# Context weights held still and two tiles of turned probabilities streamed, in a two-layer gated cross-attention kernel

## The edit

The 12 context chunks of a batch element are now the weights, and the turned probabilities of two tiles (256 columns) move. The result is already channels x rows, so the transposes of outputs and their buffer go. The reciprocal sums are then needed along the columns: ScalarE's queue stores those of a pair to DRAM (128 x 2 floats) and reads them back broadcast to 128 partitions, and VectorE multiplies both tiles at once, in place in PSUM. High parts of a pair are multiplied in the first step (24 matmuls), low parts in the second (12). A pair that straddles two batch elements is two sets of 128 columns. The scores go five tiles ahead (four before), turned tiles are in two pair buffers (a ring of three tiles before), other work uses the bank that the pair at hand does not. W1 and W2 lie in one tensor so that pair buffers fit; three semaphores are merged and two late weight loads change places.

```diff
-LEAD = 4
+LEAD = 5
 RING = 3
+TURNS = 4
...
-CT_LOAD, CX_LOAD = (-1, 0, 1), (4, 5, 6)
-CT_LOW, CX_LOW = (-1, 0, 1), (3, 4, 5)
+CT_LOAD, CX_LOAD = (-1, 0, 1), (5, 6, 7)
+CT_LOW, CX_LOW = (-2, -1, 0), (3, 4, 5)
...
-        turned = [v.bitcast(BF16).rearrange("p (a c r) -> p a c r", a=2, r=P) for v in
-                  (W1_flat[:, 2048:2048 + 2 * HALF_ROW], W2_flat[:, 0:2 * HALF_ROW], W2_flat[:, 2 * HALF_ROW:4 * HALF_ROW])]
+        turned_pair = [W[:, first:first + 2 * step].bitcast(BF16).rearrange("p (t x) -> p t x", t=2)[:, :, 0:2 * KC * P].rearrange(
+            "p t (a c r) -> p t a c r", a=2, r=P) for first, step in ((E * FF0 // 2, E * FF0 // 2), (2 * E * FF0 - KC * P, KC * P))]
+
+        def turned(tau, a):
+
+            return turned_pair[tau // 2 % 2][:, tau % 2, a]
...
+        rden_dram = nc.dram_tensor("reciprocal_rows", [PAIRS, P, 2], F32, kind="Internal").ap()
...
+        def slot_bank(slot, n=512, p=P):
+
+            return bank(6 + (slot + 1) % 2, n, p)
...
-                if tau >= RING:
-                    sp.wait_ge(sem("pv_mm"), tau - RING + 1)
-                sp.dma_start_transpose(turned[tau % RING][:, 0], prob_rows[tau % RING][0]).then_inc(sem(f"turned_hi{tau % RING}"), 16)
+                if tau >= TURNS:
+                    sp.wait_ge(sem("pv_mm"), tau - TURNS + 1)
+                sp.dma_start_transpose(turned(tau, 0), prob_rows[tau % RING][0]).then_inc(sem(f"turned_hi{tau % TURNS}"), 16)
                 sp.wait_ge(sem("p_lo"), tau + 1)
-                sp.dma_start_transpose(turned[tau % RING][:, 1], prob_rows[tau % RING][1]).then_inc(sem(f"turned_lo{tau % RING}"), 16)
+                sp.dma_start_transpose(turned(tau, 1), prob_rows[tau % RING][1]).then_inc(sem(f"turned_lo{tau % TURNS}"), 16)
...
-            def outputs(tau):
-
-                b, t = divmod(tau, BT)
-                if t == 0:
-                    pe.wait_ge(sem("cx_lo"), LOWS * (b + 1))
-                if tau >= 2:
-                    pe.wait_ge(sem("pv_out"), tau - 1)
-                if tau >= 3 and tau % 2:
-                    pe.wait_ge(sem("o_lo"), tau // 2)
-                if tau == 0:
-                    pe.wait_ge(sem("q_lo"), FIRST + H)
-                    pe.wait_ge(sem("rcol"), 1)
-                if tau % 2 == 0 and tau // 2 - 1 in SLOTS:
-
-                    kind, k = SLOTS[tau // 2 - 1]
-                    name, ahead = RELEASED_BY[kind]
-                    pe.wait_ge(sem(name), k + ahead)
-                v = turned[tau % RING]
-                for a, ready in enumerate(("turned_hi", "turned_lo")):
-                    pe.wait_ge(sem(f"{ready}{tau % RING}"), 16 * (tau // RING + 1))
+            def outputs(p, a):
+
+                if a == 0:
+                    pe.wait_ge(sem("cx_lo"), LOWS * ((2 * p + 1) // BT + 1))
+                    if p >= 2:
+                        pe.wait_ge(sem("o_lo"), p - 1)
+                    if p == 0:
+                        pe.wait_ge(sem("q_lo"), FIRST + H)
+                        pe.wait_ge(sem("rcol"), 1)
+                    if p - 1 in SLOTS:
+
+                        kind, k = SLOTS[p - 1]
+                        name, ahead = RELEASED_BY[kind]
+                        pe.wait_ge(sem(name), k + ahead)
+                for tau in (2 * p, 2 * p + 1):
+                    pe.wait_ge(sem(f"{('turned_hi', 'turned_lo')[a]}{tau % TURNS}"), 16 * (tau // TURNS + 1))
+                one_batch = 2 * p // BT == (2 * p + 1) // BT
+                for tiles in ((0, 2),) if one_batch else ((0, 1), (1, 2)):
+                    b = (2 * p + tiles[0]) // BT
+                    dst = bank(6 + p % 2, 2 * P)[:, P * tiles[0]:P * tiles[1]].rearrange("c (t r) -> c t r", r=P)
                     for c in range(KC):
                         n = LAST_KEYS if c == KC - 1 else P
                         for low in range(2 - a):
-                            last = pe.matmul(outputs_of(tau), v[0:n, a, c, :], cx_part(b % 2, low, slice(C * c, C * (c + 1)))[0:n],
-                                             start=a + c + low == 0, stop=a == 1 and c == KC - 1, skip_group_check=True)
-                last.then_inc(sem("pv_mm"), 1)
-
-            def transpose_outputs(p):
-
-                pe.wait_ge(sem("pv_out"), 2 * p + 2)
-                if p:
-                    pe.wait_ge(sem("o_lo"), p)
-                for tau in (2 * p, 2 * p + 1):
-                    last = pe.transpose(bank(TURNED)[:, P * (tau % 2):P * (tau % 2 + 1)], o_n[:, tau % 4, :], ident[:, :])
-                last.then_inc(sem("oT"), 1)
...
-                pe.wait_ge(sem("pv_out"), 2 * slot + 1)
+                if slot:
+                    pe.wait_ge(sem("o_lo"), slot)
...
-                if g >= 2 and g % 2 == 0:
-                    transpose_outputs(g // 2 - 1)
                 for k in REST_AT.get(g, ()):
                     fold_query(k)
                 if g >= 0:
-                    outputs(g)
+                    outputs(g // 2, g % 2)
...
+            def reciprocals_out(p):
+
+                act.wait_ge(sem("rden"), 2 * p + 2)
+                act.dma_start(rden_dram[p], rden[:, 2 * p % 8:2 * p % 8 + 2]).then_inc(sem("rows_out"), 16)
+
+            def reciprocals_in(p):
+
+                act.wait_ge(sem("rows_out"), 16 * (p + 2))
+                if p >= 2:
+                    act.wait_ge(sem("o_scaled"), p - 1)
+                act.dma_start(rden_all[:, p % 2], rden_dram[p].rearrange("r t -> (r t)").unsqueeze(0).broadcast_to([P, 2 * P])
+                              ).then_inc(sem(f"rden_in{p % 2}"), 16)
...
-                act.wait_ge(sem("oT"), p + 1)
-                act.activation(qo[:, 0, 2 * P * p:2 * P * (p + 1)], bank(TURNED, 2 * P), ACT.Copy).then_inc(sem("o_hi"), 1)
+                act.wait_ge(sem("o_scaled"), p + 1)
+                act.activation(qo[:, 0, 2 * P * p:2 * P * (p + 1)], bank(6 + p % 2, 2 * P), ACT.Copy).then_inc(sem("o_hi"), 1)
...
+                    if tau >= 2 and tau % 2 == 0:
+                        reciprocals_out(tau // 2 - 1)
+                    if tau >= 3 and tau % 2:
+                        reciprocals_in((tau - 3) // 2)
...
-            def scale_outputs(tau):
-
-                dve.wait_ge(sem("pv_mm"), tau + 1)
-                dve.wait_ge(sem("rden"), tau + 1)
-                if tau >= 4:
-                    dve.wait_ge(sem("oT"), tau // 2 - 1)
-                dve.tensor_scalar(o_n[:, tau % 4, :], outputs_of(tau), rden[:, tau % 8:tau % 8 + 1], None, ALU.mult
-                                  ).then_inc(sem("pv_out"), 1)
+            def scale_outputs(p):
+
+                dve.wait_ge(sem("pv_mm"), 2 * p + 2)
+                dve.wait_ge(sem(f"rden_in{p % 2}"), 16 * (p // 2 + 1))
+                outputs = bank(6 + p % 2, 2 * P)
+                dve.tensor_tensor(outputs.rearrange("c (t r) -> c t r", t=2), outputs.rearrange("c (t r) -> c t r", t=2),
+                                  rden_all[:, p % 2].rearrange("c (r t) -> c t r", t=2), ALU.mult).then_inc(sem("o_scaled"), 1)
...
+                    if tau >= 8:
+                        dve.wait_ge(sem("rows_out"), 16 * (tau // 2 - 2))
```

More of the change, by code:

```diff
@@ L63 @@
          42: ("project", 2), 49: ("project", 3), 50: ("mean", 1), 51: ("var", 1), 53: ("router", 1)}
+SLOT_OF = {work: slot for slot, work in SLOTS.items()}
 RELEASED_BY = {"query": ("q_lo", FIRST + 1), "fold": ("fold_lo", 1), "output bias": ("ob_r", 1), "output bias column": ("ob", 1),
@@ L138, in flamingo @@
         qo = sb("queries_outputs", [P, 2, H * TOK], BF16)
-        W1 = sb("W1", [P, E, FF0])
-        W2 = sb("W2", [P, E, FF0 // P, C])
+        W = sb("W1_W2_turned", [P, 2 * E * FF0 + KC * P])
+        W1 = W[:, 0:E * FF0].rearrange("p (e f) -> p e f", e=E)
+        W2 = W[:, E * FF0:2 * E * FF0].rearrange("p (e k c) -> p e k c", e=E, c=C)
         MN = sb("M_N_split", [P, 2, 2, H * C], BF16)
@@ L160, in flamingo @@
         xo_s = sb("own_xn_split", [P, 2, OWN], BF16)
-        o_n = sb("outputs_scaled", [P, 4, C])
+        rden_all = sb("reciprocals_on_all_partitions", [P, 2, 2 * P])
         ident = sb("ident", [P, P])
@@ L260, in flamingo, with slot_of @@
         SIDE = 3
-        SLOT, TURNED = 6, 7
-        def outputs_of(tau):
-            return bank(6 + tau % 2, C)
+        def slot_bank(slot, n=512, p=P):
+            return bank(6 + (slot + 1) % 2, n, p)
+        def slot_of(kind, k):
+            return SLOT_OF[kind, k]
         def scores_of(tau):
@@ L274, in query_bank @@
             if k >= H:
-                return bank(SLOT, HALF)
+                return slot_bank(slot_of("query", k), HALF)
             return bank((6, 7, 0, 1)[k % 4] if k < BEFORE_SECOND_TILE else 6 + k % 2, HALF - NQ)
@@ L281, in fold_bank, with group_bank @@
         def fold_bank(g):
-            return bank(4 + g if g < 4 else SLOT)
-        def group_bank(i):
+            return bank(4 + g) if g < 4 else slot_bank(slot_of("fold", g))
+        def group_bank(i, kind):
             n = GROUPS[i][1]
```

(67 more changed lines are left out.)

18 lines of the change are left out of this document (9 added, 9 removed).

## What the kernel has to compute

```python
q = _split_heads(Q @ Wq + bq, NUM_HEADS, QK_LEN)      # 16 batches, 56 queries, 16 heads
k = _split_heads(K @ Wk + bk, NUM_HEADS, QK_LEN)      # K = V = context, 1500 keys
v = _split_heads(V @ Wv + bv, NUM_HEADS, V_LEN)
scores = jnp.einsum('bhqd,bhkd->bhqk', q, k) * scale
attn = jax.nn.softmax(scores, axis=-1)
out = jnp.einsum('bhqk,bhkd->bhqd', attn, v)
out = out.transpose(0, 2, 1, 3).reshape(Q.shape[0], Q.shape[1], NUM_HEADS * V_LEN)
return out @ Wo + bo
...
x = x + jnp.tanh(g_xattn[0]) * _L0_xattn_ref(_layernorm(x, axis=-1), ctx_1024, ctx_1024, ...)
x = x + jnp.tanh(g_ffn[0]) * _L0_ffn_ref(_layernorm(x, axis=-1), ...)       # experts choose tokens, gelu
x = x + jnp.tanh(g_xattn[1]) * _L1_xattn_ref(_layernorm(x, axis=-1), ctx_1024, ctx_1024, mask, ...)
x = x + jnp.tanh(g_ffn[1]) * _L1_ffn_ref(_layernorm(x, axis=-1), ...)       # top-2 experts
```

## The kernel as it stood

| | |
|---|---|
| time, median of 3 (lowest to highest) | 707.74 us (706.4 to 710.42) |
| the profiled execution | 708.01 us |
| its span, slowest core (of 692.0 to 705.9) | 705.9 us |
| TensorE busy | 648.4 us (92%) |
| VectorE, ScalarE, GpSimd busy | 455.9, 477.5, 506.4 us |
| granted TensorE clock, each die's median | 0.971 and 0.971 |
| DMA packets, MB | 370349, 128.43 |

### Profiler output for the unedited kernel

The page is one execution under the profiler, slowest core; times in us unless marked ns, Lnnn a source line. Parts: engine busy times, 40 slices in busy tenths (PEclk is TensorE's granted clock), DMA queues, the critical chain, the costliest instruction groups (busy, mean ns, idle before and its releaser), DMA issues.

```text
span 705.9 us, 16919 instructions; the slowest of 8 cores (692.0 to 705.9 us)
## 1 busy us (share of the span) xinstructions
PE 648.4 (92%) x6787; PEld 488.7 (69%) x6787; DVE 455.9 (65%) x893; ACT 477.5 (68%) x642; POOL 506.4 (72%) x336
## 2 busy tenths in 40 slices
PE   5899999899999999999997799999999778599977
PEld 4457776677677787786765577877776758477877
DVE  5777666466656656556787456555678658689843
ACT  3797777577777557757875577577678677545541
POOL 6589888788797788997896689699877232358700
PEclk9999999999999999999999999999999899679988
DMA  8689999999999999999999999999998943600000
GB/s 243 173 187 186 239 189 201 223 198 249 204 231 225 209 197 220 229 227 224 203 220 178 233 226 237 195 263 231 194 234 198 184 126 74 201 16 2 2 1 4
DMA packets 370349, 128.43 MB, mean 182 GB/s; under 512 B 354416, under 2 KB 360672, under 8 KB 369888
## 3 DMA queue, kind: packets, MB, share of 16 engines
q1 hardware_dynamic: 358176, 105.59, 80.6%
q10 hardware_dynamic: 12096, 21.77, 12.3%
HBM read 36.82 MB, written 0.11 MB: 52 GB/s over the span
## 4 chain that ended last, share of the span: by engine, by line
PE 53%; DMA 15%; DVE 11%; POOL 8%; issue 7%; ACT 4%; SPq 1%; ACTq 0%; POOLq 0%; DVEq 0%
PE ps L733 16%; PE ps L592 6%; PE ps L594 6%; PE ps L593 6%; DMA W<-W 4%; DMA W<-third_probabilities 4%; DVE tile_score_maxima L1426 3%; DMA W<-work 3%; PE ps L940 3%; DMA W<-x_rows 3%; POOL work L548 3%; PE ps L979 2%; POOL W L548 2%; POOL third_probabilities L548 2%; PE ps L918 2%
## 5 line engine op out<-in xcount | busy, mean ns | idle before, releaser
L1426 DVE TENSOR_REDUCE tile_score_maxima<-ps 128x1 f32<-128x1500 f32 x112 | 192.5, 1719 | 145.8 <-PE ps L594 145.8
L733 PE MATMUL ps<-context_rows,W 128*128 128x128 bf16 (+1 forms) x2688 | 254.7, 222 | 14.5 <-DMA W<-x_rows 7.4
L733 PEld LDWEIGHTS ps<-context_rows,W 128*128 128x128 bf16 (+1 forms) x2688 | 213.3, 97 | 23.6 <-issue 13.2
L733 PE MATMUL ps<-context_rows_low,W 128*128 128x128 bf16 x1344 | 167.9, 220 | 0.0
L1091 ACT ACTIVATE work<-ps,minus_maxima 128x1500 f32<-128x1500 f32 x75 | 113.3, 1510 | 67.5 <-DVE minus_maxima L1433 67.5
L548 POOL TENSOR_TENSOR third_probabilities<-third_probabilities 128x1500 bf16<-128x1500 f32 x37 | 112.4, 3037 | 36.4 <-ACT third_probabilities L1101 31.1
L548 POOL TENSOR_TENSOR work<-work 128x1500 bf16<-128x1500 f32 x38 | 116.2, 3057 | 31.0 <-ACT work L1101 21.9
L733 PEld LDWEIGHTS ps<-context_rows_low,W 128*128 128x128 bf16 x1344 | 131.6, 98 | 5.8 <-issue 1.4
L548 POOL TENSOR_TENSOR W<-work,x_rows 128x1500 bf16<-128x1500 f32 x37 | 112.7, 3046 | 26.0 <-ACT x_rows L1101 18.4
L592 PE MATMUL ps<-context_T,queries_outputs 128*128 128x500 bf16 x336 | 128.7, 383 | 1.8 <-DVE rcol L1486 1.6
L594 PE MATMUL ps<-context_T,queries_outputs 128*128 128x500 bf16 x336 | 128.5, 382 | 0.0
(11 more groups left out here) (286 smaller groups left out, 964.4 us busy)
## 6 DMA issues: line engine op xcount, KB each, us to landing
context_rows<-in_ctx_rows ACTq DMA_DIRECT2D x42, 256.0 KB, 5.0
context_T<-in_ctx_T ACTq DMA_DIRECT2D x42, 250.0 KB, 4.4
W<-in_W SPq DMA_DIRECT2D x3, 768.0 KB, 4.8
M_N_split<-in_V SPq DMA_DIRECT2D x1, 2048.0 KB, 7.7
context_rows<-in_ctx_rows SPq DMA_DIRECT2D x6, 256.0 KB, 8.4
context_T<-in_ctx_T SPq DMA_DIRECT2D x6, 250.0 KB, 7.5
queries_outputs<-M_N_split SPq DMA_DIRECT2D x32, 46.9 KB, 2.1
W<-in_W SPq DMA_DIRECT2D x5, 256.0 KB, 4.8
```

The lines of the kernel that those rows point to most:

```text
L733: last = pe.matmul(outputs_of(tau), v[0:n, a, c, :], cx_part(b % 2, low, slice(C * c, C * (c + 1)))[0:n], start=a + c + low == 0, stop=a = ...
L1426: dve.tensor_reduce(m_raw[:, tau % 4:tau % 4 + 1], scores_of(tau), mybir.AxisListType.XY, ALU.max, negate=True).then_inc(sem("m_raw"), 1)
```

## On the chip

Change in run time: +59.5%.

The changed kernel takes 1,130.91 us (median of four, 1,126.73 to 1,140.0) against 709.08 us for the kernel before in the same timing (median of four, 706.4 to 775.7): 1.595 times as long, 95% interval 1.588 to 1.603. The forecast was 692 us.

The account below looks back on a forecast made before the run. The prediction took TensorE to set the pace in the tile loop. Gains of 12 + 4 + 4, or 20 us, less 4 us for transfers and waits, left 16 us: 692 us, range 679 to 708.

Parts of the forecast that it names:

- The step that failed: Tile loop's DMA queues: 56 stores and 56 broadcasts, about 4% of DMA span; with waits, 4 us taken back.
- The rival: Tile loop: extra packets and ScalarE's wait delay turned probabilities 0.35 us a tile, 39 us, to 727 us; slower: chance 0.14.
- TensorE's own gain: TensorE in the tile loop: 12 us from removed output transposes, about 4 us from 256-column context matmuls.
- The fourth turned tile: Tile loop: with the fifth tile of lead, covers some of TensorE's 22 us idle; part of a joint 4 us gain.
- a fifth tile of lead: Scores in the tile loop: helps cover TensorE's 22 us idle; part of the same joint 4 us gain.
- the waits that go: TensorE no longer waits for VectorE's scaled rows before an output transpose; part of the same joint 4 us gain.

## Afterwards

### Why the prediction was wrong

It said 16 us faster, 692 us; measured was 1,130.91 us, 424 us off the old time in the other direction.

**The main cause is the store and the broadcast of the reciprocals through DRAM.** Added alone to the kernel before, with their result unused, they took it from 707.24 to 1,129.77 us (one run). Taken out of the changed kernel, they brought it down from 1,131 to 739.4 us. They act on the DMA transposes that carry the probabilities: a turned tile landed 10.9 us after its issue instead of 5.4, TensorE, ScalarE and GpSimd stood waiting for these tiles, and DMA went from 15% to 53% of the chain that ended last. The packets of the two DMA queues that feed the loop took 418 us more (their time divided by 16 engines), and the kernel's span grew by 424 us.

**The step that failed: their cost was taken in proportion to bytes.** The prediction set 7 MB of broadcasts against 21.77 MB of context loads, called it 4% of the DMA engines' span, and took 4 us back for both transfers and the waits together; the term measured 392 us. The DMA engines were at 9 tenths in the whole loop of the kernel before, and the transposes were already waited for in places (15% of the chain). The runs split the term in two; no run had a broadcast without the store, so the split holds in this order only.
- The store, 128 packets of 8 bytes, costs 85 us alone (824.5 us, with VectorE multiplying by a constant, against 739.4 with neither transfer), 1.5 us each. In that run ScalarE waited only 19 us for it; the turned tiles landed at 6.9 us instead of 4.5. The Trainium skill, "DMA: Bandwidth & Descriptors", section Specifications, gives 512 bytes as the least transfer for line rate, with a read-modify-write below it. No run here varied the size of the store's packets, so whether this is what costs is open.
- The broadcast costs the other 306 us. The same number of bytes and of 1 KB packets from one row of x cost 23 us (847.1 us), from different rows of an internal DRAM tensor 41 us (865.5), from context rows 67 to 93 us (891.7 and 917.2); but one row of an internal tensor, read by all 128 packets, cost 212 us (1,037.0) and the row just stored 306. Differences of some 20 us among the cheap ones are no more than the cores of one run lie apart. A 1 KB packet took 290 to 350 ns on average with the dear sources, where the others took 81 to 99. The Trainium skill, same page, section Latency and other measured facts, has HBM access at 0.2 us on average and 2 us at high load. The mean of 0.35 us and the single packets of 1 to 2.6 us in the broadcast that was followed lie near these figures, though the longest packet of that core's broadcasts took 9.2 us. This core read DRAM at only 39 GB/s over the span, so that a high load was the reason is not shown. Why one internal row is slow and one input row is not, and why the row just stored cost some 90 us more than an old one of another tensor, stays open.

**The rival was named with a size ten times too small.** It said that extra packets and ScalarE's wait would delay the turned probabilities, and gave 0.35 us a tile, 727 us. The mechanism is the measured one; the loss was 392 us over 112 tiles, 3.5 us a tile. The range, up to 708 us, left even that mild form out. ScalarE's wait for the store, the other half of that rival, was about 6% of the slowest core's chain, some 68 us.

**TensorE's own gain was right, but was given back.** Forecast were 12 us for the output transposes and 4 us for 256-column matmuls at 112 ns. The matmuls took 109 ns, and in the kernel without the transfers a pair's context matmuls took 3.95 us, where before they took 4.34 us with their transposes: some 20 us over the loop, by these rows. Yet that kernel took 739.4 us, 4.3% more than the one before.

**The fourth turned tile did not cover waits; giving buffers back by pairs made new ones.** The prediction counted 4 us of gain for a fourth turned tile, a fifth tile of lead and the waits that go. The buffers are in fact two pairs, and a pair's buffer comes free only when all its 36 matmuls are done. SyncE waited 92.5 us for TensorE before it could issue a transpose, against 18.9 us before (slowest cores; 78 to 95 against 19 to 40 over all). With the high parts' half given back after the first 24 matmuls the kernel took 717.0 us, and the ratio to the kernel before went from 1.043 to 1.022. The rest of this loss was not isolated, nor was the fifth tile of lead tried alone; TensorE's largest wait left there, 23.8 us, is for GpSimd's low parts of the context rows.

**The clock fell with the waits, and added to them.** TensorE was granted 0.81 of its full clock in the loop against 0.99 before, while it was busy for only 62% of it and idle in between for turned tiles. The kernel before with the two transfers added shows 0.82 with the old matmuls, so the new ones are not what lowers it. Without the transfers, 24 matmuls took 2.62 us at the full clock and 5.28 us after a wait of 6.70 us, at a granted clock of 0.50. The same TensorE instructions were busy for 727.1 us in the changed kernel and 633.7 us without the transfers (core 4 of both). So up to some 90 us of the loss may have come by way of the clock; how much of it lay on the chain is open.

### What to carry to other kernels

Before a transfer is added beside DMA transposes that are waited for, don't price it by its bytes: look at what share of their time these engines are already busy, and time the transfer alone in the old kernel, its result unused. That one run would have shown the whole loss. A broadcast through an internal DRAM tensor is the kind to distrust, a few bytes a row out and one row in to all partitions, where the same from an input cost little; and when tiles are joined in pairs, count anew when each buffer comes free, as four buffers given back two by two held up their writer more than three given back singly.

### What the runs showed of the hardware that was not expected

- A store of 1 KB in 8-byte packets cost 1.5 us of kernel time, though its packets took 10 ns each on average (9 to 17 by core over all the runs with it); the transposes beside it got slower (4.5 to 6.9 us to land).
- Reading one 1 KB row of an internal DRAM tensor 128 times took 290 to 350 ns a packet, different rows of the same tensor 82 ns, one row of an input 93 to 99 ns (core 4 of single runs).
- In the broadcast that was followed, the transposes of the same core, which read and write on-chip memory only, started no packet for about 3 us and took some 7 us to return to 560 packets per half microsecond. Over all 56 broadcasts the longest gap between two transpose packets around one was 1.8 us in the median (1.7 us with the old internal row), and 0.3 to 0.8 us with the four cheap sources.
